# Another order of the first three rows in an attention kernel: row 1's first q half first

### What does this kernel compute?

```python
proj = t_emb @ W_ada.T + b_ada
scale, shift = (proj[:, :C], proj[:, C:])
mu = jnp.mean(x, axis=-1, keepdims=True)
var = jnp.mean(jnp.square(x - mu), axis=-1, keepdims=True)
h = (x - mu) * jax.lax.rsqrt(var + LN_EPS)
h = h * (1.0 + scale[:, None, :]) + shift[:, None, :]
q = (h @ Wq.T).reshape(B, T, N_HEADS, HEAD_DIM).transpose(0, 2, 1, 3)
c_kv = h @ Wkd.T
k = (c_kv @ Wku.T).reshape(B, T, N_KV_HEADS, HEAD_DIM).transpose(0, 2, 1, 3)
v = (c_kv @ Wvu.T).reshape(B, T, N_KV_HEADS, HEAD_DIM).transpose(0, 2, 1, 3)
q = q * cos + _rotate_half(q) * sin
k = k * cos + _rotate_half(k) * sin
scores = jnp.einsum('bhtd,bhsd->bhts', q, k_exp) / jnp.sqrt(jnp.asarray(HEAD_DIM, x.dtype))
attn = jax.nn.softmax(scores, axis=-1)
y = jnp.einsum('bhts,bhsd->bhtd', attn, v_exp)
out = y.transpose(0, 2, 1, 3).reshape(B, T, C) @ Wo.T
return x + out
```

### Which lines change?

Only the hand-written orders of rows 0 to 2 change, on all five lists; no operation is added or removed. TensorE makes row 1's first q half ahead of its second and of row 0's scores, and rows 1 and 2 have their k/v products earlier against the scores. VectorE splits row 2's h ahead of row 0's maxima, and makes row 1's second q half's square and k's low split ahead of row 0's first probabilities. SyncE issues row 0's first probabilities behind row 1's second q half.

```diff
             load_chunks(17, 18)
             spread_q(1, 0)
-            spread_p(0, 0)
             spread_ckv(2)
             spread_q(1, 1)
+            spread_p(0, 0)
             spread_p(0, 1)
...
             ckv_in_halves(1, 0, 1)
+            q_product(1, 0)
             q_product(1, 1)
+            kv_product(1)
             scores(0, 0)
-            kv_product(1)
-            q_product(1, 0)
+            ckv_product(2)
             scores(0, 1)
-            ckv_product(2)
             q_product(2, 1)
+            kv_product(2)
             scores(1, 0)
             pv_product(0, 0, 0)
-            kv_product(2)
             scores(1, 1)
             pv_product(0, 1, 0)
...
+            split_qt_hi(0, 1)
+            copy_v(1, 1)
+            split_chunks_hi(15, 15)
             exps(0, 0)
-            split_qt_hi(0, 1)
             exps(0, 1)
-            split_chunks_hi(15, 15)
-            copy_v(1, 1)
+            split_kt_hi(1)
             split_chunks_hi(16, 16)
             exps(0, 2)
-            split_kt_hi(1)
-            exps(0, 3)
-            split_chunks_hi(17, 18)
             split_qt_hi(1, 0)
             split_ckvt_hi(2)
+            exps(0, 3)
+            split_chunks_hi(17, 17)
             split_qt_hi(1, 1)
+            split_chunks_hi(18, 18)
...
             turn_q(0, 0)
+            normalise(2)
             square_q(0, 0)
-            turn_q(0, 1)
-            normalise(2)
             square_ckv(1)
             square_x(2)
+            turn_q(0, 1)
+            split_kt_lo(0)
             split_chunk_lo(11)
-            split_kt_lo(0)
+            square_q(0, 1)
             split_chunk_lo(12)
-            square_q(0, 1)
             split_chunk_lo(13)
             modulate_upper(2)
-            maxima(0, 0)
-            maxima(0, 1)
+            split_h_hi(2)
             turn_k(1)
-            split_chunk_lo(14)
-            square_k(1)
             row_stats(3)
             halves_counted(3)
-            invert(0, 0)
+            maxima(0, 0)
+            square_k(1)
+            turn_q(1, 0)
+            maxima(0, 1)
             aggregate(3)
-            split_h_hi(2)
-            turn_q(1, 0)
+            square_q(1, 0)
+            turn_q(1, 1)
+            square_ckv(2)
             maxima(0, 2)
             maxima(0, 3)
+            invert(0, 0)
+            split_chunk_lo(14)
+            split_kt_lo(1)
             split_chunk_lo(15)
-            square_q(1, 0)
-            turn_q(1, 1)
+            square_q(1, 1)
             square_p(0, 0)
+            split_chunk_lo(16)
             invert(0, 1)
-            split_chunk_lo(16)
-            square_ckv(2)
-            split_kt_lo(1)
-            square_q(1, 1)
+            maxima(1, 0)
+            maxima(1, 1)
             square_p(0, 1)
             split_chunk_lo(17)
             split_chunk_lo(18)
-            maxima(1, 0)
-            maxima(1, 1)
             normalise(3)
             square_x(3)
...
             split_ckvt_lo(1)
+            split_h_lo(2)
             add_k(1)
             split_qt_lo(0, 1)
+            add_q(1, 0)
             inverse_deviation(3)
+            add_q(1, 1)
             normalise_probs(0, 0)
-            split_h_lo(2)
-            add_q(1, 0)
             normalise_probs(0, 1)
-            add_q(1, 1)
+            split_qt_lo(1, 0)
+            split_ckvt_lo(2)
             normalise_probs(0, 2)
             normalise_probs(0, 3)
-            split_qt_lo(1, 0)
-            split_ckvt_lo(2)
             split_qt_lo(1, 1)
             normalise_probs(1, 1)
```

### What did one profiled run look like?

One profiled execution on the slowest core, in us unless ns is written; L12 is line 12 of the kernel. 1 busy time (PEld: TensorE's weight loads), 2 busy tenths in 40 slices (PEclk: granted clock), 3 DMA queues, 4 the chain that ended last, 5 costly groups with the idle time before them and its releaser, 6 DMA issues.

```text
span 2088.3 us, 33855 instructions
## 1 busy us (share of the span) xinstructions
PE 2043.5 (98%) x10184; PEld 1630.6 (78%) x10184; DVE 1363.1 (65%) x2458; ACT 842.2 (40%) x2837; POOL 962.9 (46%) x777
## 2 busy tenths in 40 slices
PE   6799999999999999999999999999999999999998
PEld 3678878878878878878888888888888888888775
DVE  5866666666666666656656656656666666666653
ACT  2534334344344344344344343343343343343342
POOL 0544444444444444445445445445445445435432
PEclk8999999999999999999999999999999999999999
DMA  9445445445445445445445445445445455454443
GB/s 380 115 126 141 113 121 141 113 122 140 114 123 139 114 124 138 115 124 138 114 126 138 112 127 138 111 128 137 112 129 133 115 129 130 118 130 127 111 111 91
DMA packets 308324, 271.80 MB, mean 130 GB/s; under 512 B 107857, under 2 KB 271825, under 8 KB 307281
## 3 DMA queue, kind: packets, MB, share of 16 engines
q1 hardware_dynamic: 308304, 271.58, 48.9%
HBM read 86.37 MB, written 34.08 MB: 58 GB/s over the span
## 4 chain that ended last, share of the span: by engine, by line
PE 94%; DVE 2%; DMA 1%; POOL 1%; SPq 0%; issue 0%; ACT 0%; DVEq 0%; ACTq 0%; POOLq 0%
PE bank_g L389 17%; PE bank_h L389 17%; PE bank_a L389 16%; PE bank_b L389 16%; PE bank_c L389 13%; PE bank_h L477 3%; PE bank_g L477 3%; PE bank_a L461 2%; PE bank_d L461 2%; PE bank_e L461 2%; PE bank_f L461 2%; DMA ada_w<-in_w_ada 1%; SPq L240 0%; DMA xs<-in_x 0%; DVE wo L878 0%
## 5 line engine op out<-in xcount | busy, mean ns | idle before, releaser
L1076 POOL TENSOR_TENSOR q_nat<-q_nat,turned 128x512 f32<-128x512 f32 x128 | 207.1, 1618 | 632.0 <-DVE turned L768 631.9
L389 PE MATMUL bank_g<-wo,yt 128*128 128x512 f32 x1536 | 379.4, 396 | 0.0
L389 PE MATMUL bank_h<-wo,yt 128*128 128x512 f32 x1536 | 372.4, 391 | 0.0
L389 PEld LDWEIGHTS bank_g<-wo,yt 128*128 128x128 f32 x1536 | 283.4, 188 | 110.6 <-issue 51.9
L389 PE MATMUL bank_b<-wq,ht 128*128 128x512 f32 x1536 | 363.5, 392 | 3.4 <-DVE turned L768 3.4
L389 PE MATMUL bank_a<-wq,ht 128*128 128x512 f32 x1536 | 359.9, 389 | 3.4 <-ACT pb L613 3.4
L389 PEld LDWEIGHTS bank_a<-wq,ht 128*128 128x128 f32 x1536 | 288.1, 188 | 64.8 <-issue 4.7
L389 PEld LDWEIGHTS bank_b<-wq,ht 128*128 128x128 f32 x1536 | 285.4, 189 | 60.9 <-issue 3.7
L389 PEld LDWEIGHTS bank_h<-wo,yt 128*128 128x128 f32 x1536 | 284.3, 188 | 59.4 <-issue 1.6
L602 ACT ACTIVATE qt<-q_raw 128x512 fp32r<-128x512 f32 x128 | 144.8, 1131 | 442.3 <-DMA q_raw<-qsq 442.3
L389 PEld LDWEIGHTS bank_c<-wkd,ht 128*128 128x128 f32 x1536 | 191.3, 194 | 60.7 <-issue 49.5
(11 more groups left out here) (101 smaller groups left out, 2910.8 us busy)
## 6 DMA issues: line engine op xcount, KB each, us to landing
xs<-in_x SPq DMA_DIRECT2D x64, 512.0 KB, 3.9
xt<-xsq SPq DMA_DIRECT2D x256, 128.0 KB, 2.8
q_raw<-qsq SPq DMA_DIRECT2D x512, 64.0 KB, 2.1
pa<-psq SPq DMA_DIRECT2D x256, 128.0 KB, 2.6
pb<-psq SPq DMA_DIRECT2D x256, 128.0 KB, 2.7
res<-in_x SPq DMA_DIRECT2D x64, 512.0 KB, 3.5
out_y<-res SPq DMA_DIRECT2D x128, 256.0 KB, 2.8
ada_w<-in_w_ada SPq DMA_DIRECT2D x8, 1024.0 KB, 11.8
```

The lines of the kernel that those rows point to most:

```text
L389: mm = pe.matmul(bank_ap, stationary(s, k), moving(m, k), start=(k == n_k[0] and (s, m) == PASSES[0]), stop=(k == n_k[1] and (s, m) == PAS ...
L1076: pool.tensor_tensor(q_nat[:, :], q_nat[:, :], turned[:, :], ALU.add).then_inc(q_added[n], 1)
```

### How fast was the old version?

| what | before |
|---|---|
| median of three runs | 2089.92 us (2089.45 to 2091.87) |
| profiled execution | 2090.1 us, its span 2088.3 us |
| TensorE busy | 2043.5 us, 98% of the span |
| VectorE busy | 1363.1 us, 65% |
| ScalarE busy | 842.2 us, 40% |
| GpSimd busy | 962.9 us, 46% |

### What was expected?

TensorE was taken to bound the kernel nearly everywhere, waiting only in the first rows. Most of the gain would be waited away before row 2's first q half, leaving 0 to 3 us, likeliest 1: 2089 us, 8 in 10 between 2084.3 and 2091.8.

### What happened to the run time?

Run time stayed within half a per cent, up by 0.23%.

The changed kernel takes 2095.72 us (median of 14 runs, 2093.27 to 2098.04); the kernel before 2090.57 us (14 runs, 2089.45 to 2093.54). The ratio is 1.0023, with a 95% interval of 1.0016 to 1.0030: the change makes the kernel slower by about 5 us.

What follows compares the result with a forecast made beforehand.

Steps and rivals of the forecast that it cites:

- What TensorE gains early: First rows: with row 1's first q half in front, TensorE has 5.6 us of products needing only the first turn.
- the product that waits for row 2's split h: On TensorE in the first rows: the second h product was to start some 6 us earlier.
- two waits: TensorE's waits, 3.4 us for row 0's second turned half and 3.2 us for row 2's split h: most was to go.
- only the start of row 2's first q half counts: TensorE runs without gaps from there; its start hangs on exponentials, a maximum, row 4's statistics and load, and row 3's square.
- how late row 0's first probabilities land: VectorE and queue: 2.5 us of issues for four pieces go ahead; the landing frees the second square, 96.04 us before.
- the forecast's sum: Second square near 97 us; two maxima of some 0.65 us each moved ahead, so row 3's square stays within 2 us.
- VectorE's spare time: VectorE, busy 8.45 and 9.96 of 10 us in two stretches before, has about 1.6 us to give there.
- The slower end: Later row 0 probabilities in the first rows make the time about 2094.5 us; chance of slower 0.10.

### Why was the prediction wrong?

The forecast was 2089 us, with 2084.3 to 2091.8 as its range, and a gain of 0 to 3 us. Measured were 2095.72 us against 2090.57 us, a loss of about 5 us.

**The main cause** of the loss is that row 0's probabilities come later, and that row 3's square (its transposition in 32x32 squares), and with it row 4's load, stands behind them in VectorE's list. VectorE squares the probabilities in two halves through one buffer, and four DMAs each carry a half away; VectorE now waits 3.88 us for the first half to land before it can square the second, where it didn't wait before; row 3's square then begins at 105.71 us instead of 101.98, and row 2's first q half (the query product of 8 heads, from which on TensorE has no waits until the last rows) on TensorE at 114.33 instead of 110.70. With row 3's normalisation, square and row 4's load alone put ahead of that wait, and all else as changed, the kernel took 2091.77 us, 1.0006 of the time before (0.9996 to 1.0015), so that some 4 of the 5 us came back; the same move in the kernel before was worth nothing (1.0001, 0.9992 to 1.0010).

**What TensorE gains early was right, and so was that it is not the end.** The forecast had the product that waits for row 2's split h start some 6 us earlier; it began at 78.81 us instead of 85.15, 6.3 us earlier. It also expected most of two waits to go, 3.4 us for row 0's second turned half and 3.2 us for row 2's h. The first went, though it was 2.9 us (the other 0.5 were for row 1's half); the second stayed, at 3.7 us. And it said that only the start of row 2's first q half counts, and that this hangs on row 3's square, row 4's load, its statistics and a maximum. The chain after runs just so, but the end of that product counts, not its start alone: in each of the seven other traces of this case the time by which it ends later than before is the difference of the spans within 0.3 us (6.5 and 6.3 us in the changed kernel), once the 1.6 us by which one product in the last rows varies from trace to trace are set aside.

**The step that failed is the size of one term:** how late row 0's first probabilities land. By the forecast's sum the second square came near 97 us, and row 3's square stayed where it was within 2 us. It came at 101.46 us instead of 96.04, and row 3's square 3.7 us late (1.7 us came back, as two maxima no longer stand between the two and the weight splits there were shorter). The first square began at 93.98 us instead of 89.92, 4.1 us later, since the square of row 2's latents (0.44 us), row 1's k split (2.66 us) and the square of row 1's second q half (1.08 us) stand ahead of it now. Then its four pieces waited 1.5 us behind four others on SyncE, until 96.73; issue took 2.55 us, and the wait ended 2.2 us later. The forecast named the 2.5 us of issues, but no size for the later first square, which is the larger part. With the spread's place alone changed in the kernel before, the first square came as early as before, at 89.83 us, but its pieces went out at 98.86 instead of 91.19: the four put ahead of them had to wait for a square that VectorE made at 94.97. The second square waited 7.50 us, and the kernel took 2100.3 us. So a place on SyncE's list cost 7.7 us there, not its own 2.5 us of issues.

**VectorE's spare time was read wrongly.** The forecast took the 1.6 us of idle time of the two busy stretches as what VectorE could give at most. From 80 to 90 us it did rise, from 8.45 to 9.31 us busy, but from 90 to 100 us it fell from 9.96 to 7.55. A full list says that nothing waits in the present order, not that nothing will in another. The Trainium skill, in "Perfetto Trace Analysis", section "Tensor Engine Instruction (MATMUL, LD_WEIGHTS)", says that VectorE, ScalarE and GpSimd take their instructions strictly in order. The trace agrees: row 3's normalisation stood behind the 3.88 us and ran at 104.86 us; put ahead of the wait, it ran at 98.86.

**The slower end was seen and held too unlikely.** The forecast's way to a slower end, later probabilities with 2094.5 us, is what happened, 1.2 us short of the measured time; a slower kernel had a chance of one in ten.

**The clock was left out.** The later q half also took 8.59 us instead of 5.73, at a granted clock of 0.50, 1.2 GHz, from 115 to 120 us, where it was 1.00 in the kernel before; TensorE had been busy 2.02 us of the 5 before that. With the wait ahead of it filled by 3 us of repeated products, it took 5.60 us at a clock of 1.00. So in the profiled execution 2.9 us of the loss come from the clock in this product and 3.6 us from its start. In the median the share is open: the fastest runs of the two kernels lie 3.8 us apart, the medians 5.2 us, and filling the wait took 0.9 us off the median with intervals that overlap.

**One cause is not one place in a list.** With row 0's probabilities put ahead again on VectorE and SyncE the kernel still took 2094.8 us; VectorE then waited 2.44 us for row 1's scores, whose maxima the change had moved forward; with those put back too it took 2095.31 us, and the last weight split then waited 0.90 us for ScalarE. In both the clock took its share too: the q half began 1.9 and 2.7 us later than before, but took 8.23 and 8.42 us instead of 5.73, so that it ended 4.5 and 5.4 us later. Which further moves would bring the time before back was not tried.

### What carries over to other kernels?

Before an operation is moved back in an in-order list, follow what stands behind the next operation that waits for it: here the load of row 4 hung on row 0's probabilities, for which TensorE itself could wait: it still waited 2.91 us for them in the kernel that got back 4 of the 5 us. When an order has several waits of like size ahead of one critical operation, undoing one of them may win little (0.9 us here), and moving that operation out in front of all of them most of the loss (4 of 5 us). A gain in the first wait of a ramp counts only if the last wait before the steady state moves with it: here 6.3 us were gained early, and none of them reached the end.

### What did the runs show of the hardware?

The lower clock made a wait cost more than itself. In the changed kernel's profiled execution row 2's first q half, 24 products of 512 columns, took 8.59 us at a mean granted clock of 0.64, and 5.60 us when the 3 us ahead of it were filled. In the last rows, which are the same in all kernels of this case, a wait of 1.8 us was followed by a q half of 5.68 to 5.72 us in five traces and of 7.31 to 7.33 us in three, so the clock can make 1.6 us of difference with no change in what the kernel does there. The Trainium skill says the like in "TensorE: Matmul & The Clock Gate", section "What's actually happening": where the clock rises differs from run to run of one kernel. No kernel was traced twice here; between kernels with the same last rows the traces show it, with 7.31 and 5.72 us.
